# Quads behind the following spread, and the index copies and squares on GpSimd, in a one-core ViT block with 16 experts

## The diff under test

On PE the calls `candidates(0)` to `candidates(5)` move behind one front, or in one case ahead of another work item, as the diff shows, and ScalarE's three copies of the candidates in the pair move with them. The two copies and the square that put the high indices into the other rows of `ab`, and the square of `low`, are no longer ScalarE's (in its `pair` behind fronts 17 and 18) but GpSimd's, at the end of `indices`. Each of GpSimd's new copies waits for the one before it through `start`, which waits for the semaphore and bumps another.

```diff
 # PE, pair
                 front(P, 4, par)
-                candidates(0)
...
                 front(P, 5, par)
+                candidates(0)
...
                 front(P, 6, par)
+                front(P, 7, par)
                 candidates(1)
-                front(P, 7, par)
...
                 front(P, 9, par)
-                candidates(2)
...
                 front(P, 10, par)
+                candidates(2)
...
                 front(P, 11, par)
+                front(P, 12, par)
                 candidates(3)
-                front(P, 12, par)
...
                 front(P, 14, par)
-                candidates(4)
...
                 front(P, 15, par)
+                candidates(4)
...
                 front(P, 16, par)
+                front(P, 17, par)
                 candidates(5)
-                front(P, 17, par)
 # ScalarE
-            def shift_high(P, par):
-
-                act.wait_ge(s_h, P + 1)
-                af(ab[64:128, par, 0, :, :], hf[0:64, :, :], ACT.Copy).then_inc(s_ab, 1)
-                af(ab[64:128, par, 1, :, :], hf[64:128, :, :], ACT.Copy).then_inc(s_ab, 1)
-                af(ab[0:64, par, 1, :, :], hf[64:128, :, :], ACT.Square).then_inc(s_ab, 1)
-
-            def square_low(P, par):
-                act.wait_ge(s_il, P + 1)
-                af(low[:, par, 1, :, :], low[:, par, 0, :, :], ACT.Square).then_inc(s_iq, 1)
...
                 front(P, 6)
-                copy_candidates(P, 0)
...
                 front(P, 7)
+                copy_candidates(P, 0)
...
                 front(P, 11)
+                front(P, 12)
                 copy_candidates(P, 1)
-                front(P, 12)
...
                 front(P, 16)
+                front(P, 17)
                 copy_candidates(P, 2)
-                front(P, 17)
-                if more:
-                    shift_high(P + 1, (q + 1) % 2)
...
                 front(P, 18)
-                if more:
-                    square_low(P + 1, (q + 1) % 2)
 # GpSimd, indices
                 pl.tensor_tensor(ab[0:64, par, 0, :, :], hf[0:64, :, :], hf[0:64, :, :], ALU.mult).then_inc(s_aq, 1)
+                pool.wait_ge(s_il, P + 1)
+                pl.tensor_tensor(low[:, par, 1, :, :], low[:, par, 0, :, :], low[:, par, 0, :, :],
+                                 ALU.mult).then_inc(s_iq, 1)
+                start(s_iq, P + 1)
+                pl.tensor_scalar(ab[64:128, par, 0, :, :], hf[0:64, :, :], 0.0, 1.0, ALU.add,
+                                 ALU.mult).then_inc(s_ab, 1)
+                start(s_ab, P * 3 + 1)
+                pl.tensor_scalar(ab[64:128, par, 1, :, :], hf[64:128, :, :], 0.0, 1.0, ALU.add,
+                                 ALU.mult).then_inc(s_ab, 1)
+                start(s_ab, P * 3 + 2)
+                pl.tensor_tensor(ab[0:64, par, 1, :, :], hf[64:128, :, :], hf[64:128, :, :],
+                                 ALU.mult).then_inc(s_ab, 1)
+                start(s_ab, P * 3 + 3)
```

More of the change, by code:

```diff
@@ L1044, in _ @@
             gate(2, 0)
-            shift_high(0, 0)
-            square_low(0, 0)
             def tile(t):
```

## The computation

```python
h = concat(cls_tok, tok_cls, patches(x) @ W.T + b)        # 64 images x 198 tokens x 192
h = h + attention(layernorm(h))                           # 12 heads of 16
hs = layernorm(h)                                         # 12672 tokens = 99 tiles of 128
pe = softmax(posembed @ pos_w + pos_b)                    # 16 experts x 192
y = (silu(hs @ sg_w) * (hs @ su_w)) @ sd_w
for i in range(16):
    gate_feature = hs * pe[i] @ gate_w + gate_b
    gate_weight, gate_idx = top_k(gate_feature, 96)       # of 192, sorted, for each token
    gate_weight = softmax(gate_weight)
    gathered = take_along_axis(hs, gate_idx, axis=-1)
    y = y + _moe_mlp(gathered * gate_weight, eg_w[i], eu_w[i], ed_w[i])
h = h + silu(norm(y) @ m1_w + m1_b) @ m2_w + m2_b
```

## The kernel as it stood

| | before |
|---|---|
| time, median of three | 19210.02 us |
| time of the profiled execution / its span | 19205.6 / 19203.4 us |
| VectorE busy | 17847.6 us (93%) |
| TensorE matmul busy | 16228.8 us (85%) |
| ScalarE busy | 14304.2 us (74%) |
| GpSimd busy | 9642.2 us (50%) |

### One profiled run, no edit

One profiled execution on the slowest core, in us unless ns is written; L12 is line 12 of the kernel. 1 busy time (PEld: TensorE's weight loads), 2 busy tenths in 40 slices (PEclk: granted clock), 3 DMA queues, 4 the chain that ended last, 5 costly groups with the idle time before them and its releaser, 6 DMA issues. The chain is left out here.

```text
span 19203.4 us, 547995 instructions
## 1 busy us (share of the span) xinstructions
PE 16228.8 (85%) x137424; PEld 8867.5 (46%) x137424; DVE 17847.6 (93%) x94498; ACT 14304.2 (74%) x35671; POOL 9642.2 (50%) x18053
## 2 busy tenths in 40 slices
PE   8998888888888888888888888888888888888888
PEld 6776444444444444444444444444444444444444
DVE  4445999999999999999999999999999999999998
ACT  2223887777777777787787777777877777778777
POOL 0000555555555555555555555555555555555555
PEclk9998988888888888888888888888888888888888
DMA  1000000000000000000000000000000000000000
GB/s 45 29 27 21 5 5 5 5 5 5 5 5 5 5 5 5 5 5 5 5 5 5 5 5 5 5 5 5 5 5 5 5 5 5 5 5 5 5 5 4
DMA packets 520432, 145.90 MB, mean 8 GB/s; under 512 B 439995, under 2 KB 507926, under 8 KB 516694
## 3 DMA queue, kind: packets, MB, share of 16 engines
q1 hardware_dynamic: 516886, 106.31, 2.9%
HBM read 76.98 MB, written 29.20 MB: 6 GB/s over the span
## 5 line engine op out<-in xcount | busy, mean ns | idle before, releaser
L937 ACT ACTIVATE space<-bank,hrow 128x384 f32<-128x384 f32 x12672 | 7110.9, 582 | 372.9 <-PE bank L643 293.3
L1377 DVE FIND_INDEX8 idx<-vals,left 128x8 uint16<-128x192 f32 x17424 | 5908.8, 351 | 0.0
L1374 DVE MAX8 vals<-left 128x8 f32<-128x192 f32 x17424 | 5305.5, 346 | 0.0
L643 PE MATMUL bank<-ab,spread 128*128 128x192 f16 x25344 | 4571.0, 270 | 868.6 <-ACT space L937 785.0
L1381 DVE MATCH_REPLACE8 left<-vals,left 128x192 f32<-128x192 f32 x15840 | 5299.1, 342 | 0.0
L1116 POOL TENSOR_TENSOR space<-space,mask 128x384 f32<-128x384 f32 x3168 | 2890.5, 912 | 2517.5 <-ACT space L943 2517.2
L643 PEld LDWEIGHTS bank<-ab,spread 128*128 128x128 f16 x25344 | 1983.1, 102 | 4278.1 <-ACT space L937 1825.0
L654 PE MATMUL zbank<-space,xbd 128*32 128x192 f32 x50688 | 3779.3, 374 | 0.6 <-ACT space L937 0.3
L933 ACT ACTIVATE mask<-bank,hrow 128x384 bf16<-128x384 f32 x3168 | 1848.6, 584 | 1907.4 <-PE bank L638 1906.2
L638 PE MATMUL bank<-low,spread_l 128*128 128x192 f16 x12672 | 1823.7, 274 | 1490.6 <-ACT low L924 1160.6
L638 PEld LDWEIGHTS bank<-low,spread_l 128*128 128x128 f16 x12672 | 1109.7, 105 | 2339.9 <-ACT space L937 1659.9
(11 more groups left out here) (166 smaller groups left out, 23000.1 us busy)
## 6 DMA issues: line engine op xcount, KB each, us to landing
space<-in_x SPq DMA_DIRECT2D x64, 594.0 KB, 4.3
xbd<-xn_scratch SPq DMA_DIRECT2D x1584, 6.0 KB, 1.7
h_scratch<-hout SPq DMA_DIRECT2D x64, 148.5 KB
ht<-h_scratch SPq DMA_DIRECT2D x99, 96.0 KB, 1.9
xn_scratch<-xn SPq DMA_DIRECT2D x99, 96.0 KB, 1.6
hres<-h_scratch SPq DMA_DIRECT2D x99, 96.0 KB, 1.9
out<-ot SPq DMA_DIRECT2D x99, 96.0 KB, 1.6
edn<-in_ed_w SPq DMA_DIRECT2D x2, 1152.0 KB
```

The lines of the kernel that those rows point to most:

```text
L643: ins = mm(banks[1 + n % 2][:, i * D:(i + 1) * D], spread[:, g % HALFG, :], ab[:, par, g // HALFG, :, :].rearrange("p e k -> p (e k)"), st ...
L937: af(onehot[:, j, :], src, ACT.Relu, bias=hrow[:, 0:1]).then_inc(s_oh, 1)
L1374: ve.max(v[e], src[e]).then_inc(dch, 1)
L1377: ins = ve.max_index(idx[:, par, e, 8 * r:8 * r + 8], v[e], src[e])
```

## Timing with the edit

New time over old: 1.0139, so slower.

The kernel after takes 19474.44 us (median of four runs, 19465.44 to 19494.17) against 19210.21 us before: a ratio of 1.0139 with a 95% interval of 1.0121 to 1.0156. It is 264 us slower, and outside the predicted range.

What follows compares the result with a forecast made beforehand. The prediction took VectorE, 98.5% busy in the expert stage, as the bound. Nothing removed and nothing added on the path that sets the end, a few us in the drain either way, gave 19208 us, range 19160 to 19290.

Steps and rivals of the forecast that it cites:

- That VectorE sets the pace before the change: Expert stage: VectorE is busy 172.30 of 175 us, 98.5%, against PE 142.48, ScalarE 138.62 and GpSimd 96.73 us.
- the turn of its loop: VectorE's idle 30.0 us in 2,000, eleven places at sort starts, read as its loop over tiles, untouched by the change.
- The durations: Per pair, ScalarE loses 1.44 us; GpSimd gains 2.1 us besides waits: one operation like the 0.596 us one, three at most 0.501.
- That this doesn't reach VectorE, since it runs a pair ahead: Expert stage: GpSimd's index chain ends some 2.1 to 3 us later, but none of this reaches VectorE; no change.
- That VectorE waits only for exponentials and gate features: VectorE's sorts: it waits only for exponentials two sorts old and gate features three pairs ahead.
- The rival of the prediction, that GpSimd's work slows VectorE's operations: VectorE's MAX8: GpSimd's added 2.1 us a pair holds it at its upper end, 100 us, 19310 us; slower 0.23.
- The order of the quads: PE: quads standing behind the following spread let PE run ahead of ScalarE a little, without reaching VectorE.

## Afterwards

### Why the prediction was wrong

The prediction was no change, 19208 us with a range up to 19290; the kernel took 19474.44 us, 1.39% more. The main cause: two copies and two squares, 2.24 us for each pair of experts, were put into GpSimd's index chain, between the last sorted indices and the products that start the next pair. That chain is part of a ring through GpSimd, PE and ScalarE, which then took longer for a tile of eight pairs (177.7 us) than VectorE with its eight sorts had taken (174.9 us), and held VectorE back. The four operations alone cost 476 us (19692.33 us), the new order of the quads alone nothing (19197.7 us). One more operation of 0.46 us in that chain added 360 us (19834.0 us), and one pick of 0.91 us moved from ahead of the chain to behind it, at the same load, gave back all of the loss (19209.79 us).

- **That VectorE sets the pace before the change** was right. It was busy for 172.30 of 175 us, and its remaining idle time was the turn of its loop: 235.1 us in 15,000 us before and 229.4 after.
- **The durations** were near. ScalarE lost 1075 us of busy time, 1.36 us a pair, where 1.44 had been said. GpSimd got 1347 us, 1.70 us a pair, where 2.1 had been said: the two copies took 0.35 us each and not 0.50, and the square of `low` 0.50 and not 0.60. With the waits between them the end of the index chain moved back by 2.24 us, where 2.1 to 3 had been said.
- **That this doesn't reach VectorE, since it runs a pair ahead** was the step that failed. A lead of one pair absorbs a delay that is made up for in the next pairs, not a ring that needs more than VectorE over the whole tile. I had taken the busy shares of the other engines, 81% for PE, 79% for ScalarE and 55% for GpSimd in that window, for spare time. But three engines that wait for each other in turn can fill the whole period with none of them over 85%. The spare time was in the trace before: GpSimd's wait for the sort at the head of its index chain, 126.4 us in 15,000, as an estimate about 147 us over a stage of 17,400 us, or 0.19 us a pair.
- **How much the ring grew** was left out of the prediction, and it is not the 2.24 us. In eight pairs that would be 17.9 us, and a tile took 2.8 us more. Before the change PE's first product of a pair already waited for ScalarE's square of `low` (985.4 us in 15,000); with that square on GpSimd this product starts 0.72 us sooner after the start of the chain (4.08 us in place of 4.80), and the product behind it, which needs the new copies, 0.45 us later (5.67 in place of 5.22). Most of the growth is in the third pair of each tile, 25.9 us in place of 22.5. There PE waits for a hidden row that GpSimd computes behind its longer chain, and in the stretch read behind that wait its granted clock was 0.50 where it had been 1.00. No run changes this place alone. But with the pick moved behind the chain the third pair still took 25.9 us and the time came back to 19209.79 us, since the next two pairs took 19.3 and 20.3 us; so it is the sum over the tile that counts. What each of the later starts contributes stays open.
- **That VectorE waits only for exponentials and gate features** was incomplete. Twice in a tile it needs a reciprocal deviation that stands in GpSimd's queue, and there the delay surfaced: waits of 9.3 us in 15,000 became 245.8. They are where the loss is felt, not its cause. With VectorE's two operations 3.7 us later in their sorts the time stayed at 19468.94 us, and part of the wait moved to a product of PE. With the deviations computed at the head of GpSimd's pair it fell to 19314.03 us: one of them had stood behind the weighing, where it kept the ring for about 0.96 us a tile (from 10147.04 to 10148.00 us in the trace after), an estimated 95 us of the 160. The fifth pair of a tile, where it stood, went from 22.5 to 21.1 us, and in it the clock stood at its lower level for 2.1 us in place of 3.1. How the rest of the gain comes about stays open.
- **The rival of the prediction, that GpSimd's work slows VectorE's operations**, did not happen. The Trainium skill, GPSIMD Engine Reference, Specifications, says that GpSimd and VectorE share their SBUF interfaces and contend when VectorE runs in a two-port mode or has two inputs in SBUF. This trace shows no slowing: MAX8 has a median of 345 ns before and after, with GpSimd 11 us busier in a window of 175.
- **The order of the quads** was expected to let PE run ahead a little, and it does: alone it took 19197.7 us, ratio 0.9989, and beside the four operations it was worth about 205 us. With the four operations in both kernels, it took PE's waits for ScalarE's one-hot rows before a spread product from 594.4 to 221.8 us in 15,000, and the mean granted clock from 0.876 to 0.892. It paid mainly once the ring set the time.

The Trainium skill, Perfetto Trace Analysis, Identifying the Most-Contended Engine, takes the engine of the highest occupancy as the one to work on, and under Optimization Strategy asks to follow the gaps on it to what releases them. Here VectorE has the highest occupancy before (93%) and after (92%), yet what sets the time has changed; the gaps did show that something had. Followed one step, they led to a handoff whose delay was not the cause.

The waits between the new copies (0.20, 0.19 and 0.18 us in the trace after) lie on the ring too, ahead of its second front. The copies and the last square read the high index, which the chain has waited for already, and write separate parts of `ab`. No run here leaves these waits out, so what they alone are worth is not shown.

### What to carry to other kernels

When one engine is 98% busy, ask of the others not how busy they are but how long their ring through all handoffs is: it is read from the wait at the place where the ring takes over from the busy engine. If that wait is small (126 us in 15,000 here), the ring is about as critical as the engine. Then what makes every start on it later counts in full, whatever the load of the engine that does it (0.46 us more in each chain gave 360 us). An operation that takes over from another engine on the same ring counts only by how much later the next start comes. Look at each pair of the loop for itself, and at the granted clock in it. Put behind the chain what nobody needs at once (one pick of 0.91 us moved there gave back 264 us).

### What was not expected of the hardware

- GpSimd's queue added its operations almost exactly: one more of 0.50 us, 0.46 us from start to start, gave 360 us over 792 pairs, 0.454 us each.
- A copy or square of 64 partitions is not cheaper on GpSimd by half. The copies of 64 x 192 took 348 and 352 ns, and one of 128 x 192 in single precision took 353 ns. The square of 64 x 192 took 501 ns, and one of 128 x 192 between half-precision tiles took 501 ns too, while 128 x 192 from two float inputs took 594 ns.
- A higher mean granted TensorE clock did not go with a shorter time. With the second pick behind the index chain the mean was 0.907 and the time 19209.79 us; the kernel before had 0.883 (median) at 19216.8 us in the same set of runs, and the kernel after 0.892 at 19474.44 us.
